# Centred key and value weights, a layer norm moved behind a 64x64 product, and a joined norm-and-project block in a graph transformer kernel

### What is the reference?

```python
xn = _layernorm(x, axis=-1)
x = x + _L0_gnn_ref(xn, edge_index, ...) + _L0_mix_ref(xn[None], ...)[0]
x = x + _L0_ffn_ref(_layernorm(x, axis=-1)[None], ...)[0]      # top 2 of 8 experts
xn = _layernorm(x, axis=-1)
x = x + _L1_gnn_ref(xn, edge_index, edge_attr_256, ...) + _L1_mix_ref(xn[None], ...)[0]

# _L0_mix_ref, 4 heads of 64, S = 2500
q, k, v = (split_heads(seq @ w.T) for w in (wq, wk, wv))
k = _layer_norm(k, ln_k_g, ln_k_b)          # over the 64 of a head
v = _layer_norm(v, ln_v_g, ln_v_b)
kv = jnp.einsum('bhsd,bhse->bhde', k, v) / S
ga = jnp.einsum('bhsd,bhde->bhse', q, kv)   # heads joined again behind it
return ga @ wo.T + bo

# _L1_gnn_ref
hid = jax.nn.relu((h[src] + edge_rel_emb) @ W1 + b1)
```

### Which lines change?

The weights of keys and values are loaded in `neighbour_sums` and centred there per head, so that the projections come out centred. ACT squares and copies each projection, and DVE only sums the squares and scales by the inverse root. Gain and shift leave the rows: `vk` gets a column of ones beside the keys, the scaled keys are summed, and gain and shift are put on the 64x64 products on DVE, behind the `lanes` steps. PE starts the products ten tiles behind the projections. In `mixture` the adding loop also takes the row statistics, and it loads the first weights of the edge network. "ln2" and `to_nodes_first` become one block, which stores the table in five parts. The diff is cut to its core.

```diff
             @block.gpsimd
...
@@ -416,6 +421,14 @@
                         keep_total(w_ // PER_TILE - 2)
                 keep_total(TILES - 2)
                 keep_total(TILES - 1)
+
+                dve.wait_ge(kv_loaded, 32)
+                by_head = lambda a: a.rearrange("p k (h d) -> p k h d", d=HEAD0)
+                chain.tick(nc.vector.tensor_reduce(w_mean[:], by_head(w_kv[:]), AX.X, ALU.add))
+                chain.wait(dve)
+                for k in range(KB):
+                    nc.vector.scalar_tensor_tensor(by_head(w_kv[:])[:, k], w_mean[:, k, :].unsqueeze(2).broadcast_to([128, 2 * HEADS0, HEAD0]),
+                                                   -1.0 / HEAD0, by_head(w_kv[:])[:, k], ALU.mult, ALU.add)
...
+        kv = sb("kv", [P, TILES, 2 * SIDE + 1])
...
+        by_side = lambda t: kv[:, t, 1:2 * SIDE + 1].rearrange("p (n d) -> p n d", n=2)[:, :, 0:DIM]
+        k_with_one = lambda t, b: kv[:, t, b * 128 + b:b * 128 + b + 129]
+        k_part = lambda b: vk[:, b, 1 - b:129 - b]
+        one_part = lambda b: vk[:, b, 128 * b:128 * b + 1]
+        v_block = lambda t, b: kv[:, t, 1 + SIDE + b * 128:1 + SIDE + (b + 1) * 128]
...
-                sp.dma_start(w_kv[:, :, 0:DIM], A["wk_T"].rearrange("(k p) n -> p k n", p=128)).then_inc(w_loaded, 16)
-                sp.dma_start(w_kv[:, :, DIM:], A["wv_T"].rearrange("(k p) n -> p k n", p=128)).then_inc(w_loaded, 16)
...
             @block.tensor
             def _(pe):
-                pe.wait_ge(w_loaded, 32)
-                for t in range(TILES):
-                    if t >= 2:
-                        pe.wait_ge(centred, t - 1)
+                def project(t):
+                    if t >= BANKS:
+                        pe.wait_ge(kept, t - BANKS + 1)
+                        pe.wait_ge(squared, t - BANKS + 1)
                     for k in range(KB):
-                        last = nc.tensor.matmul(projected[:, t % 2, :], xn_T[:, k, t * P:(t + 1) * P], w_kv[:, k, :],
+                        last = nc.tensor.matmul(projected[:, t % BANKS, :], xn_T[:, k, t * P:(t + 1) * P], w_kv[:, k, :],
                                                 start=(k == 0), stop=(k == KB - 1))
                     last.then_inc(projected_ready, 1)
-                for t in range(TILES):
-                    pe.wait_ge(shifted, t + 1)
+
+                def correlate(t):
+                    pe.wait_ge(scaled, t + 1)
                     for b in range(KB):
-                        last = nc.tensor.matmul(vk[:, b, 0:128], kv[:, t, DIM + b * 128:DIM + (b + 1) * 128],
-                                                kv[:, t, b * 128:(b + 1) * 128], start=(t == 0), stop=(t == TILES - 1))
-                last.then_inc(vk_ready, 1)
+                        last = nc.tensor.matmul(vk[:, b, 0:129], v_block(t, b), k_with_one(t, b), start=(t == 0), stop=(t == TILES - 1))
+                    if t == TILES - 1:
+                        last.then_inc(vk_ready, 1)
+
+                for t in range(2 * GROUP):
+                    project(t)
+                pe.wait_ge(filled, 1)
+                for t in range(2 * GROUP, TILES):
+                    project(t)
+                    correlate(t - 2 * GROUP)
+                for t in range(TILES - 2 * GROUP, TILES):
+                    correlate(t)
+                pe.wait_ge(added, GROUPS)
+                for g in range(GROUPS):
+                    last = nc.tensor.matmul(product[:, 0, 0:DIM], c.ones[:P, :], k_sum[:, g, :], start=(g == 0), stop=(g == GROUPS - 1))
+                last.then_inc(row_ready, 1)
                 pe.wait_ge(heads_ready, 1)
-                pe.wait_ge(loaded, 6 * 16)
+                pe.wait_ge(loaded, 8 * 16)
                 for b in range(KB):
                     last = nc.tensor.matmul(product[:, b, 0:DIM], heads_vk[:, b, :], w_o[:, b, :], start=True, stop=True)
                 last.then_inc(kv_wo_ready, 1)
@@ -779,70 +817,89 @@
                 def measure(g):
 
...
@@ -779,70 +817,89 @@
                 def measure(g):
 
                     for t in range(g * GROUP, (g + 1) * GROUP):
-                        dve.wait_ge(projected_ready, t + 1)
-                        nc.vector.tensor_reduce(total[:, t, :], by_head(projected[:, t % 2, :]), AX.X, ALU.add).then_inc(totalled, 1)
-                        if t > g * GROUP:
-                            sum_squares(t - 1)
-                        dve.wait_ge(totalled, t + 1)
-                        nc.vector.scalar_tensor_tensor(by_head(kv[:, t, :]), total[:, t, :].unsqueeze(2).broadcast_to([P, HEADS, HEAD0]),
-                                                       -1.0 / HEAD0, by_head(projected[:, t % 2, :]), ALU.mult,
-                                                       ALU.add).then_inc(centred, 1)
-                    sum_squares(t)
+                        dve.wait_ge(squared, t + 1)
+                        nc.vector.tensor_reduce(var[:, g, (t % GROUP) * HEADS:(t % GROUP + 1) * HEADS], by_head(square[:, t % 2, :]),
+                                                AX.X, ALU.add).then_inc(summed, 1)
                     dve.wait_ge(summed, t + 1)
                     nc.vector.tensor_scalar(var[:, g], var[:, g], 1.0 / HEAD0, LN_EPS, ALU.mult, ALU.add).then_inc(var_ready, 1)
-
-                def sum_squares(t):
-                    dve.wait_ge(squared, t + 1)
-                    nc.vector.tensor_reduce(var[:, t // GROUP, (t % GROUP) * HEADS:(t % GROUP + 1) * HEADS],
-                                            by_head(square[:, t % 2, :]), AX.X, ALU.add).then_inc(summed, 1)
 
                 def normalise(g):
                     dve.wait_ge(std_ready, g + 1)
                     inverse_root(dve, nc, chain, std[:, g], var[:, g], work)
                     for t in range(g * GROUP, (g + 1) * GROUP):
-                        nc.vector.tensor_tensor(by_head(kv[:, t, :]), by_head(kv[:, t, :]),
-                                                std[:, g, (t % GROUP) * HEADS:(t % GROUP + 1) * HEADS].unsqueeze(2)
-                                                .broadcast_to([P, HEADS, HEAD0]), ALU.mult).then_inc(scaled, 1)
-
-                nc.vector.memset(heads_vk[:], 0.0).then_inc(zeroed, 1)
+                        dve.wait_ge(kept, t + 1)
+                        sides = by_side(t).rearrange("p n (h d) -> p n h d", d=HEAD0)
+                        nc.vector.tensor_tensor(sides, sides,
+                                                std[:, g, (t % GROUP) * HEADS:(t % GROUP + 1) * HEADS].rearrange("p (n h) -> p n h", n=2)
+                                                .unsqueeze(3).broadcast_to([P, 2, HEADS0, HEAD0]), ALU.mult).then_inc(scaled, 1)
+
+                def add_keys(g):
+
+                    dve.wait_ge(scaled, (g + 1) * GROUP)
+                    nc.vector.tensor_reduce(k_sum[:, g, :], kv[:, g * GROUP:(g + 1) * GROUP, 1:1 + DIM].rearrange("p t d -> p d t"),
+                                            AX.X, ALU.add).then_inc(added, 1)
+
+                nc.vector.memset(kv[:, :, 0:1], 1.0)
+                nc.vector.memset(kv[:, :, SIDE:SIDE + 1], 1.0).then_inc(filled, 1)
+                nc.vector.memset(heads_vk[:], 0.0).then_inc(filled, 1)
                 measure(0)
                 for g in range(GROUPS):
                     if g + 1 < GROUPS:
                         measure(g + 1)
                     normalise(g)
+                    if g >= 1:
+                        add_keys(g - 1)
+                add_keys(GROUPS - 1)
                 lanes.vector_steps(dve)
+                dve.wait_ge(loaded, 8 * 16)
+                dve.wait_ge(row_ready, 1)
+
+                chain.tick(nc.vector.tensor_tensor(by_head(k_row[:]), by_head(product[:, 0, 0:DIM]),
+                                                   gain_row[:].unsqueeze(1).broadcast_to([128, HEADS0, HEAD0]), ALU.mult))
+                chain.wait(dve)
+                chain.tick(nc.vector.scalar_tensor_tensor(by_head(k_row[:]), shift_row[:].unsqueeze(1).broadcast_to([128, HEADS0, HEAD0]),
+                                                          float(NODES), by_head(k_row[:]), ALU.mult, ALU.add))
+                dve.wait_ge(vk_ready, 1)
+                for b in range(KB):
+                    nc.vector.tensor_tensor(v_col[:, b:b + 1], one_part(b), gain_col[:], ALU.mult)
+                    last = nc.vector.scalar_tensor_tensor(by_head(heads_full[:, b, :]), by_head(k_part(b)), gain_col[:],
+                                                          gain_row[:].unsqueeze(1).broadcast_to([128, 2, HEAD0]), ALU.mult, ALU.mult)
+                chain.tick(last)
+                chain.wait(dve)
+                flat = lambda a: a.rearrange("p b d -> p (b d)")
+                chain.tick(nc.vector.scalar_tensor_tensor(flat(heads_full[:]), k_row[:], shift_col[:], flat(heads_full[:]), ALU.mult, ALU.add))
+                chain.wait(dve)
+                for b in range(KB):
```

(166 more changed lines are left out.)

59 lines of the change are left out of this document (29 added, 30 removed).

### Where does the old version spend its time?

The page is one execution under the profiler, slowest core; times in us unless marked ns, Lnnn a source line. Parts: engine busy times, 40 slices in busy tenths (PEclk is TensorE's granted clock), DMA queues, the critical chain, the costliest instruction groups (busy, mean ns, idle before and its releaser), DMA issues. The chain is left out here.

```text
span 1627.9 us, 22784 instructions
## 1 busy us (share of the span) xinstructions
PE 1299.6 (80%) x7494; PEld 934.9 (57%) x7494; DVE 862.9 (53%) x2528; ACT 442.4 (27%) x874; POOL 590.8 (36%) x725
## 2 busy tenths in 40 slices
PE   0899999975588289925699999999959596993997
PEld 0556666942346167724577766767735474552886
DVE  4599999138857744455233333333338794224332
ACT  0355555101022123301122322222224313322110
POOL 0011110005730357720477777777740300001442
PEclk9999999987678689967899999999979797996999
DMA  3000000040000623362566666666510005549551
GB/s 81 7 1 2 2 2 2 2 100 6 3 10 1 219 71 99 97 141 88 170 209 207 210 207 208 209 207 209 160 53 1 1 1 166 155 105 230 177 182 63
DMA packets 79847, 165.28 MB, mean 102 GB/s; under 512 B 12973, under 2 KB 56909, under 8 KB 74353
## 3 DMA queue, kind: packets, MB, share of 16 engines
q1 hardware_dynamic: 55009, 91.16, 18.9%
q0 software_dynamic: 24720, 72.61, 14.5%
HBM read 138.11 MB, written 27.63 MB: 102 GB/s over the span
## 5 line engine op out<-in xcount | busy, mean ns | idle before, releaser
L1713 POOL DMA_INDIRECT em_gathered<-edge_table,el_which x313 | 297.9, 952 | 95.6 <-issue 71.8
L1727 PE MATMUL em_projected<-em_w,em_attr 128*128 128x256 f32 x1252 | 294.9, 392 | 40.1 <-DVE em_hidden L1798 27.5
L1727 PEld LDWEIGHTS em_projected<-em_w,em_attr 128*128 128x128 f32 x1252 | 239.4, 195 | 92.7 <-DVE em_hidden L1798 39.3
L1798 DVE TENSOR_TENSOR em_hidden<-em_projected,em_gathered 128x512 f32<-128x512 f32 (+1 forms) x157 | 107.3, 688 | 260.3 <-DMA em_gathered<-edge_table,el_which 255.3
L1818 ACT ACTIVATE em_hidden<-em_hidden 128x512 f32<-128x512 f32 (+1 forms) x157 | 98.6, 629 | 319.6 <-DVE em_hidden L1798 319.0
L387 DVE TENSOR_SCALAR nm_hot_key<-nm_key_order,nm_key_now 125x500 bf16<-125x500 int16 x500 | 178.7, 357 | 0.0
L430 PE MATMUL nm_acc<-nm_hot_key,nm_hot_a 125*125 125x500 bf16 x500 | 161.4, 399 | 0.3
L386 DVE TENSOR_SCALAR nm_hot_a<-nm_order,nm_key_now 125x125 bf16<-125x125 int16 x500 | 133.0, 266 | 0.0
L430 PEld LDWEIGHTS nm_acc<-nm_hot_key,nm_hot_a 125*125 125x125 bf16 x500 | 61.4, 134 | 77.8 <-DVE nm_hot_key L387 68.8
L2405 PE MATMUL oe_banks<-oe_wd,xn_T 128*128 x432 | 97.5, 379 | 0.0
L374 POOL TENSOR_TENSOR nm_key_now<-ek_keys,ek_window_base 125x10 f32<-125x10 f32 x100 | 24.9, 249 | 197.8 <-DVE nm_hot_key L387 194.3
(11 more groups left out here) (434 smaller groups left out, 2391.0 us busy)
## 6 DMA issues: line engine op xcount, KB each, us to landing
em_attr<-in_edge_attr_sets SPq DMA_DIRECT2D x39, 1024.0 KB
oe_table<-state SPq DMA_DIRECT2D x20, 448.0 KB
oe_wd<-in_ffn_Wd SPq DMA_DIRECT2D x8, 1024.0 KB, 12.2
em_gathered<-edge_table,el_which POOLq DMA_INDIRECT x313, 3.2
state<-in_x SPq DMA_DIRECT2D x2, 2240.0 KB
mx_w<-in_ffn_w SPq DMA_DIRECT2D x16, 256.0 KB
oe_table<-state SPq DMA_DIRECT2D x1, 2248.8 KB
mx_xn_rows<-state SPq DMA_DIRECT2D x1, 2240.0 KB
```

The lines of the kernel that those rows point to most:

```text
L1713: nc.gpsimd.indirect_dma_start(out=gathered[:, n % GATHERED, :], out_offset=None, in_=table, in_offset=bass.IndirectOffsetOnAxis(ap=lanes. ...
L1727: last = nc.tensor.matmul(projected[:, k % BANKS, n % 2, :], blocks[:, n % SET_BLOCKS, f, :], w1[:, f, :], start=(f == 0), stop=(f == KB - 1))
L1798: nc.vector.tensor_tensor(pair_slots(k), projected[:, k % BANKS, 0:width, :], gathered[:, at:at + width, :], ALU.add).then_inc(pre_ready, 1)
```

### How long did it take before?

| what | us |
|---|---|
| time, median of 3 runs (lowest to highest) | 1632.82 (1627.18 to 1633.96) |
| the profiled execution's own time, and its span | 1629.93, 1627.9 |
| `linear_attention`: first instruction; first projection | 343.54; 348.23 |
| its last `la_vk` product begins; `mixer` copy (L850) begins | 445.96; 454.76 |
| its DVE groups L783, L796, L787, L803, busy | 13.8, 13.6, 13.6, 27.3 |
| start to start of its projections, first ones; later ones | 0.85; 0.43 |
| its PE group L762 (`la_vk` products), busy | 16.9 |
| its POOL groups L823, L826 (gain, shift), busy | 28.8, 28.4 |
| its ACT group L835 (square), busy | 12.6 |
| last adding instruction of `mixture` (L1610) begins | 733.79 |
| "ln2": normalising begins (L175); transposes begin (L187) | 747.39; 747.86 |
| `edge_messages`, window 790 to 1200: POOL busy of 410 us | 298.09 |

### What did the forecast say?

Serial stages bound the kernel, with PE carrying linear attention to the last key sum: 23 us there and 13 us around the second norm, less at most 1 us for centring weights, about 35 us; 1598 us, range 1582 to 1612.

### What happened to the run time?

The kernel now needs 2.4% less time.

| | before | after |
|---|---|---|
| time, us, median of 8 runs (lowest to highest) | 1633.22 (1627.18 to 1636.25) | 1593.34 (1592.37 to 1594.64) |
| ratio to before, 95% interval | | 0.9757 [0.9745, 0.977] |
| span of the profiled execution, us | 1627.9 | 1590.0 |

What follows compares the result with a forecast made beforehand.

Steps and rivals of the forecast that it cites:

- two removals: Linear attention: POOL's 57 us of gain and shift and DVE's 27.4 us of centring leave the path; stage ends some 23 us earlier.
- the new wait: End of linear attention: lanes steps, until then hidden behind POOL, stand in DVE's stream ahead of the join, 13 us.
- POOL's 57 us of passes: Linear attention before the change: POOL's gain and shift, 57 us, were said to pace the stage's tail to 445 us.
- scaling cost 1.43 us beside POOL and should cost about 0.7 alone: DVE's scaling in linear attention: 1.43 us a tile beside POOL, about 0.7 alone, like other passes of 512 columns.
- 64 us to the last key sum: Linear attention: the part carried by PE, up to the last key sum, counted at 64 us.
- about 0.8 us of products a tile: PE in linear attention: products cost about 0.8 us a tile, with ten tiles hidden behind projections.
- the 24.6 counted: End of linear attention: lanes steps 13 us, join 3 us and small products 8.6 us.
- the prediction's sum was 13 us: Around the second norm: statistics about 2 us, joined block about 3 us, table store from 11.4 to about 4 us.
- The statistics in the adding loop: In `mixture`: 6.6 us of statistics move into a DVE loop with little slack, worth about 2 us.
- Joining norm and projection: Second norm: drops a weight wait of about 3 us, overlaps transposes and bias with 19.2 us of projections; about 3 us in all.
- Centring the weights: In `neighbour_sums`: costs DVE 2.6 us, of which at most 1 us shows.
- The way to a slower kernel: PE's projections at 0.85 us instead of 0.43 through DVE waits: costs some 40 us, ends near 1637 us; slower had chance 0.02.

### Why was the prediction right, point by point?

The prediction was 1598 us, 35 us faster; the kernel took 1593.34 us, 39.9 us faster. The main cause is linear attention: with it alone changed, the kernel took 1602.8 us against 1628.18 us for the kernel before in the same set of runs. That is 25.4 us faster, where the whole change gives 39.6 us.

Within that stage the prediction named two removals, DVE's centring passes and POOL's gain and shift, and the new wait. The first removal, with what came along with it, carries most of the gain. With gain and shift put back on POOL and the weights still centred and loaded early, the copy that ends the stage began at 432.30 us, 22.5 us earlier than the 454.76 before. The kernel took 1592.71 us, 0.9778 of the kernel before against 0.9757 for the whole change, which the noise does not separate. With centring put back on DVE and gain and shift left on the products, the copy began at 442.27 us, 12.5 us earlier. Both together gave 26.4 us, not 35.0. Part of that difference is counted twice: both runs keep the early load of the weights, which took away a wait of 4.7 us (343.54 to 348.23 us in the kernel before). With it counted once the two make about 30 us, an estimate.

The larger part is thus the centred weights, with the early load, the four buffers for projections instead of two, and ACT's copy that come with them: before, POOL had waited for rows that DVE scaled, until 376.52 us and then 5.60 and 5.73 us between groups; in the run with POOL's passes put back it started at 367.04 us and waited 0.86 us twice. Of these 22.5 us the earlier first projection (344.40 instead of 348.23 us) accounts for 3.8. Centring, the buffers and ACT's copy were not run apart, so how the rest divides among them is open. The prediction gave the tail of the stage to POOL's 57 us of passes, but taking them away added only 4 us in the stage (428.40 instead of 432.30), because the lanes steps no longer ran beside them.

That was the prediction's new wait. It said that the lanes steps, hidden behind POOL before, would now stand ahead of the join and cost 13 us. They took 14.1 us. With their first half moved forward the copy began at 418.25 us instead of 428.40, and the kernel took 1576.13 us, 0.9691 of the kernel before instead of 0.9757. So the change gave back over 10 us of its own gain.

The step "scaling cost 1.43 us beside POOL and should cost about 0.7 alone" was right: it took 0.686 us, and 1.379 us again with POOL's passes put back. The Trainium skill, SBUF — State Buffer, section "Who interferes with whom", says that a DVE instruction with two inputs in SBUF contends with a GpSimd instruction that reads SBUF, and that tensor_reduce, the instruction of the sums here, never does. The traces agree: the scaling, with two inputs in SBUF, doubled beside POOL, and none of the 20 sums of squares took over 689 ns before, though POOL was at work from 376.52 us on. They take 685 ns after.

Mis-sized was the term "64 us to the last key sum": it took 60.4 us (343.48 to 403.86). The prediction counted 38 us of projections and about 0.8 us of products a tile, ten tiles of them hidden behind projections, and does not say what else the 64 hold, so the 3.6 us cannot be put down to one part of it. The traces do show two things that it had otherwise. First, 0.8 us was the mean of two kinds. In the kernel before, ten tiles ran alone, each behind a wait for POOL, at 1.22 us a tile and a granted clock of 0.50; the other ten ran in a row, 4.63 us together, at a clock of 1.00:

```profile
410.88 4.63 PE L762 MATMUL la_vk<-la_kv 125*128 125x128 f32 x40
...
445.96 1.22 PE L762 MATMUL la_vk<-la_kv 125*128 125x128 f32 x4 [1.47 <-POOL la_kv L826]
```

Queued between projections they were not hidden, but lengthened a tile from 1.72 us, four projections of 0.43, to 2.17 us, the step from one tile's products to the next (368.20 to 370.37 us): 0.45 us a tile. Second, PE did not carry the part to its end. From 387.82 us DVE worked almost without a gap, 15.8 of 16.1 us, of which 7.1 us were three key sums. The lanes steps, the join and the small products came to 25.2 us (403.86 to 429.0) against the 24.6 counted.

Around the second norm the prediction's sum was 13 us (its terms add to 12.4), and the runs leave 14 for it. Its three terms are read here from stretches of the traces; no run changed one of them alone. The statistics in the adding loop were to bring 2 us. The loop begins with a wait of 1.5 to 2.7 us for the first expert answer, which varies in either form. From the end of that wait to normalising, the old form (statistics behind the loop) took 33.3 and 34.7 us in two traces and the new one 32.4 to 32.5 in four: 0.9 to 2.3 us less. It did not come from slack between DVE's instructions: each tile grew from 0.99 to 1.31 us, the whole 0.33 us of the statistics. What went, besides the pass of 6.63 us behind the loop, were DVE's waits for later answers, 1.3 and 2.5 us in the old form and none in the new.

Joining norm and projection was to bring 3 us and brought 5 to 6 (30.4 and 29.8 us from normalising to the last bias, against 24.3 to 25.3). The first projection now begins 1.8 us behind the first normalising instruction (722.74 against 720.97 us) instead of 11.2 (758.56 against 747.39), as the transposes no longer run ahead of all projections for 7 us and the weight wait and the block's end are gone. In return the transposes take 0.22 us a tile within PE's stream. The table in parts was to bring 7.4 us and brought 7.9: from the last bias to POOL's first instruction of the next block 12.2 us became 4.3.

Centring the weights was to show at most 1 us in the graph sums. Linear attention began at 343.2 to 344.4 us in four traces with it, at 343.54 us before, and at 342.68 us in the run that left it out: an effect of that size cannot be told from the spread. The way to a slower kernel, PE held at its lower clock by waits on DVE, did not come: the granted clock was 0.92 up to the key sums, against 0.76 in the part before that DVE paced (343.4 to 434 us). From POOL's first instruction of the edge stage to the end the kernel after took 840.3 us against 837.9 before. In all six traces this stretch took 835.9 to 840.5 us, old and new forms mixed, so these 2.5 us lie within its spread.

### What carries over to other kernels?

Before work is taken off an engine, look at what else runs behind it: a chain that was hidden becomes the end of the stage, and an instruction that waits for a round through DRAM holds all that stands behind it in the same stream. The gains of two removals on two engines cannot simply be added: each has to be priced with the other done, and what both have in common counted once. Before a group's mean goes into a sum, see whether it mixes instructions that waited with instructions that ran in a row. Moving a pass into a loop that its engine already fills saves only as much as the engine waited there.

### What did the runs show of the hardware?

- The key sums read 1280 values a partition with a step between the values of one sum, 5 values to a sum, in 2.41 us, 1.88 ns a value. The sum over the weights read 1024 values in order, 64 to a sum, in 1.21 us, 1.18 ns a value. Whether the step or the many short sums cost the time was not separated.
- The adding loop's idle gaps of about 0.1 us between dependent instructions took up none of the statistics: 0.32 us more a tile for a pass that had taken 0.33 us by itself.
- The products of one tile took PE 1.22 us alone at a granted clock of 0.50, 0.46 us in a row at 1.00, and lengthened PE's stream by 0.45 us when queued between projections.
